# The causal mask as step rows inside the query and key stacks of a fused transformer block

## The chip, the cores and the metric

The kernel runs on one core of one Trainium2 chip, as one program. The metric is the device time of that core in microseconds (us), the median of several executions. The engines are TensorE (PE, with its weight loads as PEld), VectorE (DVE), ScalarE (ACT), GpSimd (POOL) and SyncE (SP), which issues every DMA of this kernel on one queue over 16 DMA engines.

## The reference

Eight independent sequences (a batch each) of 512 tokens and 256 features go through one block: causal self-attention, cross-attention to a second input of 512 tokens, and a GELU network. There are 16 heads of 16 features. Cut to what matters:

```
x = layer_norm(h);  q, k, v = split(x @ c_attn_w + c_attn_b)
w = q k^T / 4;      w = where(key <= query, w, -huge)         # self
h = h + softmax(w) v @ attn_proj_w + b
x = layer_norm(h);  q = x @ q_attn_w + b;  k, v = split(ctx @ x_kv_w + b)
w = q k^T / 4 + where(key <= query + 2, 0, -huge) + scorer_logits[key]   # cross
h = h + softmax(w) v @ x_proj_w + b
x = layer_norm(h);  h = h + gelu(x @ fc_w + b) @ mlp_proj_w + b
```

## The kernel before

Sixteen attentions (n = 0 to 15; self and cross of the eight batches, alternating in the middle of the run) stand one behind the other in slots X (self) and Y (cross). A slot has 48 beats: 16 heads of 3 tiles. A written plan (`PLAN`, `UNUSUAL`) says in which beat each dense product, norm and load of neighbouring batches stands; every engine walks through the same list, so its order is fixed. In each beat stand, in this order, an M tile, an S tile, perhaps PV, MT, ON, and what the plan puts there.

- **M** (L552 to L580): scores for the row maxima. The query block of 128 tokens is the weight, the keys up to the diagonal stream past it: 512, 384, 256 and 128 columns (two more for cross) for query blocks 3, 2, 1, 0. Then a second product adds the mask of the diagonal block into the same PSUM columns (L577: identity as weight, 128 or 130 columns of `mask`). M runs 18 beats ahead of S, in three PSUM banks; DVE reads each bank (L810) and gives it back.
- **S** (L581 to L598): the scores again, keys as weight, with two more rows that subtract the row maximum; ACT exponentiates (L699), POOL zeroes the masked half (L968), PV multiplies by the values.
- **MT**: the maxima of four heads are turned on PE, copied by DVE, and SP writes them into two rows of the query stack (L505); the S tiles of these heads wait for that DMA.
- **Stacks**: `q_stack` and `k_stack` (two of each, by the parity of n, each in two halves of 8 heads) hold bfloat16 parts of the queries and keys, 96 rows, loaded by SP with six DMAs of 128 KB for each half (`dq1`, `dk1`, `dq2`, `dk2`: L501). Row 96 and up: for cross three rows for the logits (against ones in the query stack), then two rows of -1 against the maxima. `rows_for_cross` (L443) writes these for n = 2 by DMAs from one-row constants, and for n = 15, the one cross attention that uses the other pair of stacks, by copying five rows of `k_stack` and three of `q_stack`.
- **Start**: SP issues all weights, then waits for POOL's constants and writes the rows of -1 (L439). The constants lie in the upper part of `inner`, which the GELU network of batch 0 later overwrites.

SP works its list in order. An MT stands in beats 7, 19, 31 and 43 of every slot, ahead of what the plan puts into the same beat.

Of the kernel before, what the change touches and what calls it, by code (L numbers as in the profile page):

```python
# [28 lines left out]
BF16 = mybir.dt.bfloat16  # L29
# [19 lines left out]
NEG = -3.0e38  # L49
STACK = 6 * HD  # L50
LAST = {"self": 0, "cross": 2}
KMAX = {"self": STACK, "cross": STACK + 3}
KALL = {kind: KMAX[kind] + 2 for kind in KMAX}

# [8 lines left out]
for _name, _n in (("ln1_g", HC), ("ln1_b", HC), ("lnx_g", HC), ("lnx_b", HC), ("ln2_g", HC),  # L63
# [46 lines left out]
    ("Y", NB - 1): """0:dk2.1 0:u.6 0:y.2 0:f.7 0:dR 2:u.7 3:G.3 5:y.3 4:R1 8:v2.0> 9:v2.1> 12:ta1.0 13:ta1.1 14:p1.0 15:p1.1 18:tx.0  # L110
# [145 lines left out]
def block_kernel(nc, x, ctx, logits, w_qkv, w_proj1, w_q2, w_kv2, w_proj2, w_fc, w_mlp, cols, rows, out):  # L256
    with ExitStack() as stack:
# [24 lines left out]
        mask = {"self": sb("mask_self", [P, P], BF16), "cross": sb("mask_cross", [P, P + 2], BF16)}  # L282
# [16 lines left out]
        key_parts = inner[0:1, 3:5, :].bitcast(BF16).rearrange("p a (b t) -> p (a b) t", t=T)  # L299
        signs_both = inner[0:3, 5, :].bitcast(BF16)  # L300
# [7 lines left out]
        q_stack = [[sb(f"q_stack_{k}{h}", [KALL["cross"], NH // 2, T], BF16) for h in range(2)] for k in range(2)]  # L308
        k_stack = [[sb(f"k_stack_{k}{h}", [KALL["cross"], NH // 2, T], BF16) for h in range(2)] for k in range(2)]
# [23 lines left out]
        const_rows_loaded = sem("const_rows_loaded")  # L333
        cross_rows_loaded = sem("cross_rows_loaded")
# [77 lines left out]
        def mask_of(kind, q):  # L412

            return mask[kind][:, 0:widths(kind)[q] - P * q]
# [11 lines left out]
        def _(sp):  # L426
# [5 lines left out]
            for dst, src in ((proj1_w, w_proj1), (kv2_w, w_kv2), (q2_w, w_q2), (proj2_w, w_proj2),  # L432
                             (fc_w, w_fc), (mlp_w, w_mlp)):
                sp.dma_start(dst[:], src.rearrange("(c p) n -> p c n", p=P)).then_inc(weights_loaded, 16)

            sp.wait_ge(consts_pool, POOL_CONSTS)
            for turn_ in range(2):
                for half in range(2):
                    sp.dma_start(k_stack[turn_][half][KMAX["self"]:KALL["self"], :, :],  # L439
                                 signs["minus"][0:2, :].unsqueeze(1).to_broadcast([2, NH // 2, T])  # L440
                                 ).then_inc(const_rows_loaded, 16)

            def rows_for_cross(n):  # L443

                if n == 2:
                    sp.wait_ge(consts_dve, DVE_CONSTS)
                for half in range(2):
                    queries, keys = q_stack[n % 2][half], k_stack[n % 2][half]
                    if n == 2:
                        for dst, src in ((keys[KMAX["cross"]:KALL["cross"], :, :], signs["minus"][0:2, :]),  # L450
                                         (queries[STACK:KMAX["cross"], :, :], signs["plus"][:])):
                            sp.dma_start(dst, src.unsqueeze(1).to_broadcast([src.shape[0], NH // 2, T])
                                         ).then_inc(cross_rows_loaded, 16)
                        for r in range(3):
                            sp.dma_start(keys[STACK + r:STACK + r + 1, :, :],
                                         key_parts[0:1, r:r + 1, :].to_broadcast([1, NH // 2, T])).then_inc(cross_rows_loaded, 16)
                    elif n == 2 * NB - 1:
                        sp.dma_start(keys[STACK:KALL["cross"], :, :], k_stack[0][half][STACK:KALL["cross"], :, :]
                                     ).then_inc(cross_rows_loaded, 16)
                        sp.dma_start(queries[STACK:KMAX["cross"], :, :], q_stack[0][half][STACK:KMAX["cross"], :, :]  # L460
                                     ).then_inc(cross_rows_loaded, 16)

            def body(like, i):
                for (name, part, blike, b, at, g), seen in ordered(like, i):
# [18 lines left out]
                    if name in ("dq1", "dk1", "dq2", "dk2"):  # L483
# [9 lines left out]
                        if name == "k2" and part == 1:  # L493
                            rows_for_cross(n)
                        src = parts[name[0]]
                        for p_, ready in ((0, hi), (1, mid), (2, lo)):
                            if ready is not hi or kind == "self":
                                sp.wait_ge(ready[name], (b + 1) * HC)
                            for r, which in enumerate(PARTS[name[0]]):
                                if which == p_:  # L500
                                    sp.dma_start(dst[r * HD:(r + 1) * HD, :, :],  # L501
                                                 src[part * P // 2:(part + 1) * P // 2, p_].rearrange("p c t -> p (c t)")).then_inc(stack_loaded[name][part], 16)
                    if name == "MT":
                        sp.wait_ge(max_rows_ready, at.n * NG + g + 1)
                        sp.dma_start(q_stack[at.n % 2][g // 2][KMAX[at.kind]:KALL[at.kind], g % 2 * GH:(g % 2 + 1) * GH, :],  # L505
                                     max_rows[:]).then_inc(max_loaded, 16)
                    if name == "m":
# [7 lines left out]
        def _(pe):  # L515
            pe.wait_ge(consts_pool, POOL_CONSTS)
# [23 lines left out]
            def body(like, i):  # L540
# [127 lines left out]
                if like == FIRST:  # L668
                    pe.wait_ge(weights_loaded, 6 * 16)
# [352 lines left out]
```

## Time and profile before

| | |
|---|---|
| three executions | 1196.74, 1196.74, 1201.37 us; median 1196.74 |
| the profiled execution | 1197.22 us, of which its span is 1195.5 |
| mean granted TensorE clock | 0.979 |
| instructions | 20,614 |
| busy: PE, DVE, ACT, POOL | 91%, 66%, 51%, 37% of the span |

The profiled execution lies 0.5 us above the median. The span has a start of some 218 us, in which the first attentions are filled in and DMAs are often full; then a pattern that repeats every 137.3 us, one batch (a self and a cross attention) in each, up to about 1041 us; then the last batch's network. "Chain" below means the profile's chain of waits: from the last instruction back, at each step to what released it, so that its pieces add up to the span.

### The profile page before, as it was taken

To read this page: it belongs to the slowest core of one execution; us is meant where nothing else is said; L and a number is where in the kernel's file an instruction comes from. 1 tells how busy PE (TensorE), PEld (TensorE's weight loads), DVE (VectorE), ACT (ScalarE), POOL (GpSimd) and SP (SyncE) were. 2 spreads that over 40 slices of the span, in tenths; PEclk is the share of its full clock that TensorE was granted. 3 is DMA by queue.
4 is the path that set the end of the run, shared out by engine and by line. 5 is a ranking of instruction groups with operands and counts; after the bars stand their busy time and mean duration, and the time that the engine had idled before them with its cause. 6 is when DMAs were issued, how large, how long until landed. Compare 5 with 4: busy or idle time off the path is not lost.

```text
span 1195.5 us, 20614 instructions
## 1 busy us (share of the span) xinstructions
PE 1089.0 (91%) x7360; PEld 655.0 (55%) x7360; DVE 789.3 (66%) x1898; ACT 611.8 (51%) x1154; POOL 440.3 (37%) x805
## 2 busy tenths in 40 slices
PE   5769889899999999999999999999899998998877
PEld 2335546464566546664566645675466645564545
DVE  3658477777776777667866777667876677565223
ACT  1136445656644574546644565545744475456422
POOL 3214443444243524235333433435332333324220
PEclk9789999999999999999999999999999999899989
DMA  8882267262524345261344536263254412400000
GB/s 234 109 123 33 45 80 117 39 87 28 88 50 72 51 72 72 51 93 28 64 58 68 72 51 93 37 83 50 48 77 63 58 29 49 59 15 2 9 9 18
DMA packets 53528, 74.16 MB, mean 62 GB/s; under 512 B 9571, under 2 KB 27939, under 8 KB 53412
## 3 DMA queue, kind: packets, MB, share of 16 engines
q1 hardware_dynamic: 53428, 72.86, 39.4%
q8 instruction: 59, 0.97, 0.4%
q14 instruction: 41, 0.34, 0.1%
HBM read 17.45 MB, written 4.19 MB: 18 GB/s over the span
## 4 chain that ended last, share of the span: by engine, by line
PE 68%; DVE 11%; ACT 8%; issue 5%; DMA 3%; SPq 2%; POOL 2%; DVEq 0%; ACTq 0%; POOLq 0%
PE dense L536 17%; PE dense L530 14%; PE pv_out L608 11%; PE max_scores L574 9%; PE scores L594 9%; DVE row_max L810 4%; PE max_scores L577 3%; PE dense L524 3%; SPq L501 2%; ACT inner L725 2%; ACT probs L699 1%; DVE rest_k L843 1%; PE dense L631 1%; DMA q_stack<-parts_q 1%; DVE rest_q L843 1%
## 5 line engine op out<-in xcount | busy, mean ns | idle before, releaser
L699 ACT ACTIVATE probs<-scores 128x512 f32<-128x512 f32 (+3 forms) x768 | 383.3, 529 | 326.6 <-PE scores L594 322.5
L810 DVE TENSOR_REDUCE row_max<-max_scores 128x1 f32<-128x512 f32 (+6 forms) x1024 | 443.7, 480 | 146.7 <-PE max_scores L577 145.1
L968 POOL TENSOR_SCALAR_AFFINE_SELECT probs<-probs 128x256 f32<-128x256 f32 x512 | 215.2, 439 | 502.6 <-ACT probs L699 502.2
L574 PE MATMUL max_scores<-k_stack,q_stack 96*128 96x512 bf16 (+7 forms) x1024 | 285.4, 305 | 17.4 <-DVE row_max L810 10.9
L594 PE MATMUL scores<-q_stack,k_stack 98*128 98x512 bf16 (+7 forms) x1024 | 266.8, 302 | 25.4 <-ACT probs L699 17.6
L608 PE MATMUL pv_out<-probs,v_ones 128*32 128x512 f32 (+6 forms) x2048 | 166.4, 442 | 0.0
L574 PEld LDWEIGHTS max_scores<-k_stack,q_stack 96*128 96x128 bf16 (+1 forms) x1024 | 100.8, 98 | 94.7 <-issue 50.2
L594 PEld LDWEIGHTS scores<-q_stack,k_stack 98*128 98x128 bf16 (+1 forms) x1024 | 89.8, 98 | 89.6 <-ACT probs L699 28.6
L536 PE MATMUL dense<-mlp_w,inner 128*128 128x256 f32 x512 | 124.0, 389 | 9.4 <-DVE rest_k L843 4.2
L530 PE MATMUL dense<-feat_b,fc_w 128*128 128x512 f32 x256 | 123.9, 610 | 2.5 <-ACT rest_k L734 1.1
L536 PEld LDWEIGHTS dense<-mlp_w,inner 128*128 128x128 f32 x512 | 95.3, 192 | 29.8 <-DVE rest_k L843 5.4
L577 PE MATMUL max_scores<-mask_self,ident_b 128*128 128x128 bf16 x512 | 100.9, 223 | 0.0
L577 PE MATMUL max_scores<-mask_cross,ident_b 128*128 128x130 bf16 (+1 forms) x512 | 100.0, 221 | 0.0
L608 PEld LDWEIGHTS pv_out<-probs,v_ones 128*32 128x32 f32 x2048 | 54.2, 110 | 77.1 <-issue 63.8
L577 PEld LDWEIGHTS max_scores<-mask_cross,ident_b 128*128 128x128 bf16 x512 | 50.6, 99 | 38.4 <-issue 21.5
L725 ACT ACTIVATE inner<-dense,col 128x512 f32<-128x512 f32 x64 | 44.1, 689 | 52.9 <-PE dense L530 52.5
L530 PEld LDWEIGHTS dense<-feat_b,fc_w 128*128 128x128 f32 x256 | 45.8, 193 | 42.2 <-issue 33.1
L577 PEld LDWEIGHTS max_scores<-mask_self,ident_b 128*128 128x128 bf16 x512 | 51.2, 100 | 30.1 <-issue 14.0
L530 PE MATMUL dense<-feat_a,qkv_w 128*128 128x512 f32 x128 | 63.8, 627 | 1.0 <-ACT feat_a L708 1.0
L536 PE MATMUL dense<-proj_w,feat_b 128*128 128x256 f32 x256 | 62.0, 386 | 1.6 <-ACT feat_b L713 1.6
L958 POOL TENSOR_TENSOR parts_q<-rest_q,parts_q 128x512 bf16<-128x512 f32 x32 | 37.8, 1182 | 69.5 <-DVE parts_q L847 69.5
L877 DVE SCALAR_TENSOR_TENSOR hidden<-dense,hidden 128x256 f32<-128x256 f32 x32 | 13.6, 424 | 66.6 <-PE dense L536 66.6
(87 smaller groups left out, 1258.1 us busy)
## 6 DMA issues: line engine op xcount, KB each, us to landing
q_stack<-parts_q SPq DMA_DIRECT2D x192, 128.0 KB, 4.9
k_stack<-parts_k SPq DMA_DIRECT2D x192, 128.0 KB, 5.7
x_in<-in_x SPq DMA_DIRECT2D x8, 512.0 KB, 8.5
x_in<-in_ctx SPq DMA_DIRECT2D x8, 512.0 KB, 8.0
hidden<-in_x SPq DMA_DIRECT2D x8, 512.0 KB, 6.1
out_y<-hidden SPq DMA_DIRECT2D x32, 128.0 KB, 1.7
fc_w<-in_w_fc SPq DMA_DIRECT2D x1, 1024.0 KB, 10.5
mlp_w<-in_w_mlp SPq DMA_DIRECT2D x1, 1024.0 KB, 15.0
```

The costliest lines, as they stand in the source:

```text
L524: last = pe.transpose(dst[:, t * P:(t + 1) * P], src[:, t, part * P:(part + 1) * P], ident[:])
L530: last = pe.matmul(dst, w[:, c, at:at + P], src[:, c, :], start=(c == 0), stop=(c == HC - 1))
L536: last = pe.matmul(dst, src[:, c, t * P:(t + 1) * P], w[:, c, at:at + H], start=(c == 0), stop=(c == chunks - 1))
L574: pe.matmul(max_scores[:, bank, c0:c0 + W[q]], queries[0:rows_, head, q * P:(q + 1) * P], keys[0:rows_, head, 0:W[q]], start=True, stop=False)
L577: last = pe.matmul(max_scores[:, bank, c0 + q * P:c0 + W[q]], ident_b[:], mask_of(at.kind, q), start=False, stop=True)
L594: last = pe.matmul(scores[:, part % EXP_BANKS, c0:c0 + w], keys[0:rows_, head, kb * P:(kb + 1) * P], queries[0:rows_, head, q0:T], start=T ...
L608: last = pe.matmul(pv_out[32 * j:32 * j + 32, q0:T], v_ones[at.n % 2][:, part, head * VW:head * VW + 32], probs[:, head % (2 * GH), c0:c0 ...
L699: nc.scalar.activation(probs[:, head % (2 * GH), c0:c0 + w], scores[:, part % EXP_BANKS, 0:w], ACT.Exp, scale=SCALE).then_inc(exp_done, 1)
L725: nc.scalar.activation(inner[:, part, :], d, ACT.Identity, bias=column("fc_b", part)).then_inc(inner_ready, 1)
L810: last = nc.vector.tensor_reduce(row_max[:, g % 2, c:c + 1], max_scores[:, part % MAX_BANKS, c0:c0 + W[q]], AX.X, ALU.max)
L958: nc.gpsimd.tensor_tensor(parts[name[0]][:, 2, part, :], rest[name[0]][:, part, :], parts[name[0]][:, 1, part, :], ALU.subtract).then_inc( ...
L968: nc.gpsimd.affine_select(out=v, in_=v, compare_op=ALU.is_ge, fill=0.0, base=q0 - kb * P + LAST[at.kind], pattern=[[0, 2], [1, P]], channe ...
```

## The change

**The mask.** The product with `mask` (L577) goes. Instead the stacks have 26 more rows ("steps") that make the mask inside the score product: 26 x 5 = 130 covers the 128 tokens of a diagonal block, each row serving five query positions with powers of two. For query blocks 1 to 3 the M product is cut in two: the columns left of the diagonal block with 99 rows, the diagonal block (128 columns, 126 in one case) with all 127 rows. Block 0 is one product of 127 rows. Self now uses the same 99 and 101 rows as cross, with three rows of zeros for the logits.

On PE at the first head of the run there stood (`max_scores` is M's PSUM tile, `mask_self` the mask):

```order
L574 MATMUL max_scores<-k_stack,q_stack 128x512
L577 MATMUL max_scores<-mask_self,ident_b 128x128
L574 MATMUL max_scores<-k_stack,q_stack 128x384
L577 MATMUL max_scores<-mask_self,ident_b 128x128
L574 MATMUL max_scores<-k_stack,q_stack 128x256
L577 MATMUL max_scores<-mask_self,ident_b 128x128
L574 MATMUL max_scores<-k_stack,q_stack 128x128
L577 MATMUL max_scores<-mask_self,ident_b 128x128
```

and now, for the same head:

```order
L604 MATMUL max_scores<-k_stack,q_stack 128x384
L607 MATMUL max_scores<-k_stack,q_stack 128x128
L604 MATMUL max_scores<-k_stack,q_stack 128x256
L607 MATMUL max_scores<-k_stack,q_stack 128x128
L604 MATMUL max_scores<-k_stack,q_stack 128x128
L607 MATMUL max_scores<-k_stack,q_stack 128x128 x2
```

The first row of the second piece is query block 3 left of its diagonal block; the last stands for blocks 1 and 0. Eight products of 1792 columns have become seven of 1280.

**The rows.** POOL makes the step patterns at the start (ten dependent selects and two copies, in front of batch 0's first norm). SP writes ten constant-row DMAs for stacks 0 at the start and ten for stacks 1 behind n = 1's last key load, the three logit rows and 26 shifted step rows for n = 2, half by half, and for n = 15 one copy of 31 rows for each half. Every query load has a seventh DMA, which puts zeros into the two maximum rows (`no_max`), since the 127-row product reads them.

On SP at the end of the run, from the last MT of attention 13 on, there stood (`hidden` is the residual of batch 7, `max_rows` an MT):

```order
L505 DMA q_stack<-max_rows 2x16x128 x2
L501 DMA k_stack<-parts_k 16x4x1024 x6
L505 DMA q_stack<-max_rows 2x16x128
L458 DMA k_stack<-k_stack 5x4096
L460 DMA q_stack<-q_stack 3x4096
L458 DMA k_stack<-k_stack 5x4096
L460 DMA q_stack<-q_stack 3x4096
L501 DMA k_stack<-parts_k 16x4x1024 x6
L468 DMA hidden<-in_x 128x4x256
L505 DMA q_stack<-max_rows 2x16x128 x2
L501 DMA q_stack<-parts_q 16x4x1024 x12
```

and now:

```order
L529 DMA q_stack<-max_rows 2x16x128 x2
L475 DMA k_stack<-k_stack 31x4096
L523 DMA k_stack<-parts_k 16x4x1024 x6
L529 DMA q_stack<-max_rows 2x16x128
L485 DMA hidden<-in_x 128x4x256
L529 DMA q_stack<-max_rows 2x16x128
L475 DMA k_stack<-k_stack 31x4096
L523 DMA k_stack<-parts_k 16x4x1024 x6
L529 DMA q_stack<-max_rows 2x16x128
L518 DMA q_stack<-no_max 2x32x128
L523 DMA q_stack<-parts_q 16x4x1024 x6
L518 DMA q_stack<-no_max 2x32x128
```

Four copies that stood together have become two, each in front of the key loads of its own half; the second stands behind the MT of beat 7 of the last Y slot (the plan's one edit, `0:dk2.1` to `8:dk2.1`).

**The weights.** `fc_w`, `proj2_w` and `mlp_w` are issued behind two MTs of n = 1 instead of at the start. PE waits for them at batch 0's second projection.

```diff
+STEP = 5
+STEPS = -(-(P - 1) // STEP)
+KSTEP = KALL + STEPS
+STEP_Q = [2.0 ** (50 - 25 * i) for i in range(STEP)]
+STEP_K = [-2.0 ** (25 * j - 52) for j in range(1, STEP + 1)]
+LOADS = {"q": 7, "k": 6}
...
-    ("Y", NB - 1): """0:dk2.1 0:u.6 0:y.2 0:f.7 0:dR 2:u.7 3:G.3 5:y.3 4:R1 8:v2.0> 9:v2.1> 12:ta1.0 13:ta1.1 14:p1.0 15:p1.1 18:tx.0
+    ("Y", NB - 1): """8:dk2.1 0:u.6 0:y.2 0:f.7 0:dR 2:u.7 3:G.3 5:y.3 4:R1 8:v2.0> 9:v2.1> 12:ta1.0 13:ta1.1 14:p1.0 15:p1.1 18:tx.0
...
+        def mask_from(kind, q):
+            return 0 if q == 0 else P * q + LAST[kind]
...
+            def constant_rows(turn_):
+                for half in range(2):
+                    queries, keys = q_stack[turn_][half], k_stack[turn_][half]
+                    for dst, src in ((queries[STACK:KMAX, :, :], signs["plus"][:]), (keys[STACK:KMAX, :, :], no_bias),
+                                     (keys[KMAX:KALL, :, :], signs["minus"][0:2, :]),
+                                     (queries[KALL:KSTEP, :, :], step_q),
+                                     (keys[KALL:KSTEP, :, :], step_k[:, LAST["cross"]:LAST["cross"] + T])):
+                        sp.dma_start(dst, src.unsqueeze(1).to_broadcast([src.shape[0], NH // 2, T])
+                                     ).then_inc(const_rows_loaded[turn_], 16)
...
                 elif n == 2 * NB - 1:
-                        sp.dma_start(keys[STACK:KALL["cross"], :, :], k_stack[0][half][STACK:KALL["cross"], :, :]
-                                     ).then_inc(cross_rows_loaded, 16)
-                        sp.dma_start(queries[STACK:KMAX["cross"], :, :], q_stack[0][half][STACK:KMAX["cross"], :, :]
-                                     ).then_inc(cross_rows_loaded, 16)
+                    sp.dma_start(keys[STACK:KSTEP, :, :], k_stack[0][half][STACK:KSTEP, :, :]).then_inc(loaded, 16)
...
+                            if name[0] == "q" and ready is hi:
+                                sp.dma_start(dst[KMAX:KALL, :, :].rearrange("r h (t p) -> r (h t) p", p=P),
+                                             no_max[:].unsqueeze(1).to_broadcast([2, NH // 2 * TB, P])
+                                             ).then_inc(stack_loaded[name][part], 16)
...
+                        if n == 1 and name == "k1" and part == 1:
+                            constant_rows(1)
...
+                        if at.n == 1 and g == 1:
+                            load(late_loaded, (fc_w, w_fc))
+                        if at.n == 1 and g == 2:
+                            load(late_loaded, (proj2_w, w_proj2), (mlp_w, w_mlp))
...
-                            pe.matmul(max_scores[:, bank, c0:c0 + W[q]],
-                                      queries[0:rows_, head, q * P:(q + 1) * P],
-                                      keys[0:rows_, head, 0:W[q]], start=True, stop=False)
-                            last = pe.matmul(max_scores[:, bank, c0 + q * P:c0 + W[q]], ident_b[:],
-                                             mask_of(at.kind, q), start=False, stop=True)
+                            m0 = mask_from(at.kind, q)
+                            if m0 > 0:
+                                pe.matmul(max_scores[:, bank, c0:c0 + m0],
+                                          queries[0:KMAX, head, q * P:(q + 1) * P],
+                                          keys[0:KMAX, head, 0:m0], start=True, stop=True)
+                            last = pe.matmul(max_scores[:, bank, c0 + m0:c0 + W[q]],
+                                             queries[0:KSTEP, head, q * P:(q + 1) * P],
+                                             keys[0:KSTEP, head, m0:W[q]], start=True, stop=True)
...
+            for n, fill in enumerate(STEP_Q):
+                pool.wait_ge(consts_pool, 7 + n)
+                nc.gpsimd.affine_select(out=one_step_q, in_=one_step_q, compare_op=ALU.not_equal, fill=fill, base=-n,
+                                        pattern=[[1, P]], channel_multiplier=-STEP).then_inc(consts_pool, 1)
...
```

## Rows read from the trace of the kernel before

**Rows 1.** The page, busy us, share of the span, instructions.

```profile
PE 1089.0 (91%) x7360; PEld 655.0 (55%) x7360; DVE 789.3 (66%) x1898; ACT 611.8 (51%) x1154; POOL 440.3 (37%) x805
```

**Rows 2.** Busy time in one period: us, engines, clock, DMA share, GB/s.

```profile
492.10:629.40 137.30, 132.04 (x919) 80.64 (x918) 99.86 (x236) 75.47 (x145) 54.68 (x99) 1.00 0.41 63
```

**Rows 3.** The chain of waits from 218 to 1041 us, shares by line.

```profile
by line: PE dense L536 18.9%; PE dense L530 15.6%; PE pv_out L608 13.2%; PE scores L594 10.0%; PE max_scores L574 9.9%; DVE row_max L810 4.0%; PE max_scores L577 3.9%; PE dense L524 3.7%; ACT inner L725 1.9%; ACT probs L699 1.6%; DVE rest_k
```

**Rows 4.** The chain within a period, pieces: start us, us, what.

```profile
504.90 0.11 PE max_scores L574
505.01 0.06 PE max_scores L577
505.07 0.06 PE max_scores L574
...
505.35 0.22 PE max_scores L574
...
507.58 0.17 PE max_scores L574
```

**Rows 5.** The page, groups: busy us, mean ns; idle before: DVE's maxima.

```profile
L810 DVE TENSOR_REDUCE row_max<-max_scores 128x1 f32<-128x512 f32 (+6 forms) x1024 | 443.7, 480 | 146.7 <-PE max_scores L577 145.1
```

**Rows 6.** Timeline of POOL at the start: start us, us, instruction.

```profile
1.25 0.51 POOL L901 MEMSET inner<- 3x512 bf16 x1
...
2.46 0.29 POOL L904 TENSOR_SCALAR_AFFINE_SELECT ident<-ident 128x128 f32<-128x128 f32 x1 [0.24 <-POOL inner L902]
...
6.93 0.24 POOL L919 TENSOR_SCALAR var_eps<-mean_var 128x4 f32<-128x4 f32 x1 [3.66 <-DVE mean_var L790]
```

**Rows 7.** Timeline of SP's queue, the first stack load.

```profile
20.82 3.84 SPq L501 DMA_DIRECT2D q_stack<-parts_q  x6
```

**Rows 8.** Windows, while only stack loads run: last, DMA share and GB/s.

```profile
24.00:26.00 2.00, 2.00 (x11) 1.58 (x10) 1.59 (x4) 0.34 (x1) 1.32 (x2) 1.00 1.07 119
```

**Rows 9.** Timeline of SP and PE: MTs and the S tiles behind them.

```profile
66.52 0.67 SPq L505 DMA_DIRECT2D q_stack<-max_rows  x1
...
73.60 0.61 PE L594 MATMUL scores<-q_stack,k_stack 98*128 98x512 bf16 x1 [5.48 <-DMA q_stack<-max_rows]
...
88.15 13.73 SPq L505 DMA_DIRECT2D q_stack<-max_rows  x2
...
93.70 0.38 PE L594 MATMUL scores<-q_stack,k_stack 98*128 98x512 bf16 x1
...
127.80 0.39 PE L594 MATMUL scores<-q_stack,k_stack 98*128 98x512 bf16 x1 [1.42 <-DMA q_stack<-max_rows]
```

**Rows 10.** DMA view, 112.5 to 114.5 us, 40 slices: GB/s, packets.

```profile
GB/s 0 0 0 0 0 0 0 0 0 0 0 0 328 0 0 0 20 41 0 41 41 0 41 20 20 41 0 41 21 0 0 0 20 20 20 41 41 20 20 20
DMA packets 29, 0.04 MB, mean 22 GB/s; under 512 B 2, under 2 KB 28, under 8 KB 28
```

**Rows 11.** DMA view, 988 to 994 us, 40 slices: busy tenths, GB/s, packets.

```profile
DMA  0000000000094050000941005000900004648008
GB/s 0 0 0 0 0 0 0 0 0 0 0 164 55 0 55 0 0 0 0 109 55 55 0 0 55 0 0 0 164 0 0 0 0 178 232 137 205 0 14 109
DMA packets 94, 0.24 MB, mean 40 GB/s; under 512 B 26, under 2 KB 26, under 8 KB 78
```

**Rows 12.** Timeline of SP's queue at the last attentions.

```profile
964.53 3.79 SPq L501 DMA_DIRECT2D k_stack<-parts_k  x6
982.01 0.65 SPq L505 DMA_DIRECT2D q_stack<-max_rows  x1
988.28 0.81 SPq L458 DMA_DIRECT2D k_stack<-k_stack  x1
...
998.70 0.65 SPq L505 DMA_DIRECT2D q_stack<-max_rows  x1
```

**Rows 13.** Timeline of PE: attention 14's first S, attention 15's first M.

```profile
988.31 0.38 PE L594 MATMUL scores<-q_stack,k_stack 101*128 101x512 bf16 x1
...
1038.83 0.39 PE L574 MATMUL max_scores<-k_stack,q_stack 99*128 99x512 bf16 x1 [0.33 <-DMA q_stack<-parts_q]
```

More of the change, by code:

```diff
@@ L332, in block_kernel @@
         consts_dve = sem("consts_dve")
-        const_rows_loaded = sem("const_rows_loaded")
-        cross_rows_loaded = sem("cross_rows_loaded")
+        ident_made = sem("ident_made")
+        late_loaded = sem("late_loaded")
+        const_rows_loaded = [sem(f"const_rows_loaded_{turn_}") for turn_ in range(2)]
+        cross_rows_loaded = [sem(f"cross_rows_loaded_{half}") for half in range(2)]
         x_loaded = sem("x_loaded")
@@ L445, in rows_for_cross @@
+            def rows_for_cross(n, half):
+                keys, loaded = k_stack[n % 2][half], cross_rows_loaded[half]
                 if n == 2:
                     sp.wait_ge(consts_dve, DVE_CONSTS)
[L447 to L452, printed above, removed]
[L453 to L461 removed]
@@ L463, in body @@
+            sp.wait_ge(consts_pool, POOL_CONSTS)
+            constant_rows(0)
             def body(like, i):
@@ L492, in body @@
                         wait(sp, scores_made, (n - 1) * BEATS - (BEATS // 2 if part == 0 else 0))
-                        if name == "k2" and part == 1:
-                            rows_for_cross(n)
+                        if name == "k2":
+                            rows_for_cross(n, part)
                         src = parts[name[0]]
@@ L594, in body @@
                             last = pe.matmul(scores[:, part % EXP_BANKS, c0:c0 + w],
-                                             keys[0:rows_, head, kb * P:(kb + 1) * P],
-                                             queries[0:rows_, head, q0:T], start=True, stop=True)
+                                             keys[0:KALL, head, kb * P:(kb + 1) * P],
+                                             queries[0:KALL, head, q0:T], start=True, stop=True)
                             c0 += w
@@ L656, in body @@
                     elif name in ("p1", "p2"):
+                        if name == "p2" and part == 0 and blike == 0:
+                            pe.wait_ge(late_loaded, 3 * 16)
                         pe.wait_ge(turned["ta1" if name == "p1" else "ta2"], (b + 1) * HC)
@@ L718, in body @@
                                 for half in range(2):
-                                    wait(act, stack_loaded[name[0] + n][half], seen(f"d{name[0]}{n}.{half}") * 96)
+                                    wait(act, stack_loaded[name[0] + n][half], seen(f"d{name[0]}{n}.{half}") * LOADS[name[0]] * 16)
                         act.wait_ge(dense_made, made)
@@ L895, in _ @@
         def _(pool):
-            nc.gpsimd.memset(ident[:], 0.0).then_inc(consts_pool, 1)
-            for kind in mask:
-                nc.gpsimd.memset(mask[kind][:], 0.0).then_inc(consts_pool, 1)
-            nc.gpsimd.memset(minus_half[:], -0.5).then_inc(consts_pool, 1)
+            nc.gpsimd.memset(ident[:], 0.0).then_inc(ident_made, 1)
+            nc.gpsimd.memset(minus_half[:], -0.5).then_inc(ident_made, 1)
+            pool.wait_ge(ident_made, 2)
+            nc.gpsimd.affine_select(out=ident[:], in_=ident[:], compare_op=ALU.not_equal, fill=1.0, base=0,
+                                    pattern=[[-1, P]], channel_multiplier=1).then_inc(ident_made, 1)
@@ new lines, in _ @@
+            for n, fill in enumerate([STEP_K[-1]] + STEP_K[:-1]):
+                pool.wait_ge(consts_pool, 7 + STEP + n)
+                compare, base, way = (ALU.is_ge, STEP - 1, 1) if n == 0 else (ALU.not_equal, -n, -1)
+                nc.gpsimd.affine_select(out=one_step_k, in_=one_step_k, compare_op=compare, fill=fill, base=base,
+                                        pattern=[[-way, P]], channel_multiplier=way * STEP).then_inc(consts_pool, 1)
+            pool.wait_ge(consts_pool, 7 + 2 * STEP)
@@ L912, in add_row @@
+            for four, one in ((step_q, one_step_q), (step_k[:, LAST["cross"]:LAST["cross"] + T], one_step_k)):
+                nc.gpsimd.tensor_copy(four.rearrange("p (t q) -> p t q", q=P),
+                                      one.unsqueeze(1).to_broadcast([STEPS, TB, P])).then_inc(consts_pool, 1)
+            pool.wait_ge(ident_made, 3)
             def add_row(dst, src, name):
```

73 lines of the change are left out of this document (35 added, 38 removed).

## The prediction

> **What bounds the kernel now.** I read the page first: PE is busy 91% of the span [rows 1], which alone says little, since its ends are modelled and its stages differ. So next the windows, cut by the 137.3 us period. In one period PE is busy 132.0 us, DVE 99.9, ACT 75.5, and the clock is full [rows 2]: in the middle of the run PE is the bound and DVE has 27% to spare. Then the chain of waits over the six periods from 218 to 1041 us, 823 us [rows 3]: the score product of M (L574) holds 9.9% of it and the mask product (L577) 3.9%, together 113.6 us. The whole of M would be 6 x 32 heads at the price of one head. That price I read from the pieces of one head where PE runs without a gap [rows 4]: 0.22, 0.17, 0.11 and 0.06 us for 512, 384, 256 and 128 columns and four masks at 0.06, so 0.80 us. 192 x 0.80 is 153.6 us, and 113.6 of it, 74%, decides the time. The rest is hidden: DVE's maxima hold 4.0% of the chain [rows 3]. The start, up to 218 us, is another matter: there the DMA engines are full for long stretches (share 1.07, [rows 8]), and the time is set by when stack loads land.
>
> **The M tiles.** After the change a head's pieces are 384+128, 256+128, 128+128 and 128 columns: 0.17+0.06, 0.11+0.06, 0.06+0.06, 0.06, together 0.58 us, 0.22 less. A 128-column piece with a weight load of its own already stands in a row of such pieces at 0.06 [rows 4], so the second weight load of the same queries should hide as the mask's did. From 218 to 964 us (5.4 periods, 173 heads) the part on the chain is 173 x 0.22 x 0.74 = 28 us. Less than nothing it can't be there, and more than 28 only if M were wholly on the chain (38). Not all of it will come: DVE's maxima take 1.73 us a head (443.7 us over 256 heads, [rows 5]) against PE's 0.58 for M, so where several beats stand without a dense product, PE will now wait for a bank. I take a quarter off: 21 us, bounds 14 and 28. The heads after 964 us give 2 more.
>
> **The start.** (a) POOL has the constants ready at some 3.3 us now and wants to start batch 0's norm at 6.93 us [rows 6], on the chain. A select takes 0.29 us, and each of the ten new ones waits for the one before it, some 0.08 more: 3.7 us. The memsets (0.51 us for 512 columns, less for 128, [rows 6]) come to 1.9, the identity to 1.5. The two copies of 512 columns the trace does not show; between the memset's 0.51 and, four times a select of 128, 1.2 us each, I take 0.85. From 0.8 us on this ends at 9.2: the norm starts 2.3 us later (1.6 to 3.0). (b) The ten constant-row DMAs for stacks 0 lie beside the norm and the first products: SP starts them at 9.2 us and issues in 0.65 us each, until 16 us; the first stack load wants the queue at 20.8 [rows 7], now some 2 us later. Taking 2.25 MB of weights out of this stretch gains nothing by itself: no product waits for them there. (c) Every query load gets a seventh DMA, 0.64 us of SP (six take 3.84, [rows 7]). Where loads set the time, once ahead of the first M and four times before 218 us, I take 0.6 + 2 x 1.0 us; 32 of them in the periods lie in SP's idle time. (d) The ten rows behind n = 1's last key load are new in front of the MT issued at 88.15 us. An MT behind full queues lands late: that of 66.5 us let S start at 73.60 [rows 9]. The rows are 16 to 208 packets of 1 KB; if a DMA uses as many engines as it has rows that divide evenly (below), the first engine gets 112 of them, at 0.1 us each (28 packets in some 1.2 us over two or three engines, [rows 10]) 11 us of work from about 88 on; the S tile that wants the MT stood at 93.70 [rows 9], so PE waits about 3.5 us (0 to 7). (e) For n = 2 eight DMAs now go half by half instead of ten together, which ends the wait of 1.42 us at 127.80 [rows 9]. (f) M's saving before 218 us: L577's pieces on the chain there are some 5 us. Sum: 2.3 + 2.6 + 3.5 - 1.4 - 5 + about 1 for a later first load is 3 us slower, bounds -2 and +9. The late weights cost nothing: the DMA engines stand idle between the two MTs concerned and batch 0's second projection.
>
> **The 31-row copies.** This is the step that decides. For n = 15 the rows of stacks 0 are copied to stacks 1. Before, they were copies of 5 and 3 rows. In the DMA view of that moment [rows 11] a slice is 0.15 us, so one packet of 8 KB is 55 GB/s and three are 164: 16 packets of 8 KB or more, one a row. The first copy's five start within 0.45 us of each other, three in the same slice; they can't be on one engine, as a slice that holds one packet shows 4 or 5 tenths of 16 engines x 0.15 us, so 1.0 to 1.2 us for one packet. The second copy's three start 1.2 us after the first's first three: the same engines again, one after the other. Before that, the 2- and 3-row DMAs for n = 2 [rows 10] show slices of 0.05 us with one or two packets of 1 KB (20 or 41 GB/s), never more: 40 packets dribble through two or three engines, where sixteen would have taken them at once. So here a DMA used as many engines as it had rows, and every load with 128 or 16 rows used sixteen: shares were always equal. 31 rows have no equal shares but one engine with 31 packets. A packet of 8 KB costs 1.07 us at the pace of the full loads (128 KB over 16 engines at 119 GB/s, [rows 8]), so a copy holds that engine 31 x 1.07 = 33 us; at 1.2 it is 37, at 1.0 31.
>
> The Trainium skill, "DMA: Bandwidth & Descriptors", section "Why a DMA increments its semaphore by 16 and not by 1", says it so: a DMA is put on the largest number of engines up to 16 that divides the slowest dimension of source and destination, always the lowest-numbered ones, and it gives 127 partitions as a case of one engine. The trace agrees for 2, 3 and 5 rows, and no row here shows a prime above 16. By that rule the 33 us stand.
>
> What waits: every later DMA needs the first engine too, and a queue works in order (the MT of 66.5 us, above). The first copy is issued where the key load of 964.53 stood [rows 12]; packets start 1.4 us after the issue (988.28 to 989.65, [rows 11, 12]), so the engine is busy from 965.9 to 999, with the six key loads behind it to 1005.5 (1.07 us each), and only then comes the MT of 982.01. S of attention 14 stood at 988.31 [rows 13]; it starts at about 1006.5: 18 us late. The second copy goes right behind the MT of 998.70 [rows 12]; from it 0.65 + 1.4 us to the first packet, 33.2 for the copy, 6.4 for the key loads, 12.8 for the twelve query loads and 1 to land are 55.5 us to attention 15's first M, which stood 40.1 us behind that MT [rows 13]: 15.4 us more. Together 34 us, between 29 (at 1.0) and 42 (at 1.2), and no other engine has work that fills it, since PE works its list in order. If the 31 rows go over all sixteen engines, two packets each, it is 2 us, hidden.
>
> **Sum**, against the profiled execution's 1197.2: -21 - 2 + 3 + 34 = +14, so 1211 us.
>
> **Rivals.** *The copies spread.* If 31 rows are dealt out in unequal shares, the 34 us are gone and the time is 1197.2 - 21 - 4 + 3 = 1175 us, faster. For it: no trace row shows an unequal number. Against it: all row counts seen got equal shares. It decides from about 20 us of copy upwards: a copy that ends before the MT behind it is needed costs nothing (23.8 us lie between 964.53 and 988.31, of which the key loads need 6.4). *PE does not get shorter.* If cutting a product in two costs what the mask cost (a second weight load of the same queries that does not hide, some 0.07 us three times a head), M saves nothing, and with the start and the copies it is 1197.2 + 3 + 34 = 1234. Against it: the mask's weight loads did hide. *DVE takes over.* If every bank is awaited, half the 28 us are lost, and it is 1218; this lies in my range.
>
> **Numbers.** One engine, 0.70; spread, 0.22; PE not shorter, 0.08. The forecast's own range is 1198 to 1224 (14 to 28 us for M, -2 to +9, 29 to 42, not all at their ends together). The range that holds eight in ten must reach into the spread case: 1174 to 1226. A measurement of this kernel tells about 0.5% (6 us) from no change. In the forecast's case it is slower by more in 0.8, the same in 0.17; spread, faster in 0.9, else the same; the third is slower. So faster 0.22, same 0.14, slower 0.64.
>
> **What would show it.** No L577-like product and M pieces of 0.58 us a head on the chain, a period of 132 to 134 us; the first norm on POOL near 9 us; S waiting for `max_rows` near 970 to 990 us for 15 us or more, and the first M of attention 15 some 55 us behind an MT, with a DMA share of about 0.06 in those stretches. Wrong I am if that share is high for 2 us only, or if the period stays at 137.

## The result and the profile after

The changed kernel takes 1184.71 us (median of 4 runs, 1183.13 to 1186.00) against 1196.74 us: ratio 0.9878, 95% interval 0.9857 to 0.9899, so 1.2% faster (the two medians alone give 1.0%). The forecast was 1211 us, slower. The profiled execution took 1183.6 us, its span is 1181.9 us.

First part 1 of the page, and then a window over one period, from one MT to the same MT two attentions later. They answer to [rows 1, 2].

```profile
PE 1050.8 (89%) x7104; PEld 631.7 (53%) x7104; DVE 795.3 (67%) x1898; ACT 605.6 (51%) x1154; POOL 447.1 (38%) x818
```

```profile
400.76:534.54 133.78, 126.41 (x890) 77.53 (x889) 100.17 (x236) 75.03 (x145) 55.64 (x100) 1.00 0.44 65
```

PE is busy 38 us less, and the period is 133.78 us, not 137.30. DVE's work in it is as before. Next the chain of waits by line, from 218 to 1028 us (the same six periods), and the pieces of one head in it. They answer to [rows 3, 4].

```profile
by line: PE dense L564 19.3%; PE dense L558 15.3%; PE pv_out L638 12.6%; PE scores L624 8.9%; PE max_scores L604 5.3%; DVE row_max L842 4.0%; PE dense L552 3.6%; PE max_scores L607 3.2%; issue 2.6%; ACT probs L731 2.5%; ACT inner L757 1.9%;
...
415.04 0.17 PE max_scores L604
415.21 0.06 PE max_scores L607
...
415.48 0.11 PE max_scores L604
415.60 0.06 PE max_scores L607
...
418.69 0.06 PE max_scores L604
418.75 0.12 PE max_scores L607 x2
```

A head's M pieces are 0.17 + 0.06 + 0.11 + 0.06 + 0.06 + 0.12 = 0.58 us, the forecast's number; M holds 8.5% of the chain, where the two lines of [rows 3] held 13.8%. DVE's maxima hold 4.0% as before: they did not take over.

Now the copies. The first rows are SP's queue at the end of the run, which answer to [rows 12]; then windows of 8 us (last columns: clock, DMA share, GB/s); then the DMA view of 3 us of the second copy, from 998 us on, when its key loads have ended on the other engines. It answers to [rows 11] (40 slices of 0.075 us).

```profile
949.80 0.63 SPq L475 DMA_DIRECT2D k_stack<-k_stack  x1
950.47 5.14 SPq L523 DMA_DIRECT2D k_stack<-parts_k  x6
967.29 0.67 SPq L529 DMA_DIRECT2D q_stack<-max_rows  x1
...
985.20 0.68 SPq L529 DMA_DIRECT2D q_stack<-max_rows  x1
985.99 0.62 SPq L475 DMA_DIRECT2D k_stack<-k_stack  x1
986.66 6.62 SPq L523 DMA_DIRECT2D k_stack<-parts_k  x6
1006.51 0.66 SPq L529 DMA_DIRECT2D q_stack<-max_rows  x1
```

```profile
958.00:966.00 8.00, 7.97 (x55) 3.63 (x59) 6.08 (x11) 5.48 (x11) 3.91 (x5) 1.00 0.07 27
```

```profile
GB/s 0 0 109 0 0 0 109 0 0 0 109 0 0 0 109 0 0 0 109 0 0 0 109 0 0 0 109 0 0 0 0 109 0 0 0 109 0 0 0 109
DMA packets 10, 0.08 MB, mean 27 GB/s; under 512 B 0, under 2 KB 0, under 8 KB 0
```

This is the reading that decides. The share of 0.07 is one engine of sixteen (1/16 is 0.06), and it lasts: 31 rows do go to a single engine, as forecast. But in these stretches that engine ends a packet of 8 KB every four slices, 0.30 us, and not every 1.07. The trace's records of single packets say more. The first copy, issued at 949.80, runs from 951.07 to 965.06 us: ten packets at 0.36 to 1.07 us, most of them while the key loads work on the other engines, then 21 at 0.31. The key loads' own packets on this engine follow until 967.05, and the MT behind them is issued at 967.29. The second copy ends at 1001.27, its key loads at 1003.28, and the next MT comes at 1006.51. Nothing waits for either. The copies agree with the Trainium skill's rule that the forecast quoted ("DMA: Bandwidth & Descriptors", "Why a DMA increments its semaphore by 16 and not by 1"): 31 rows, one engine, share 0.07.

### The profile page after: what moved, and what is told of

The parts are those of the page before. It is cut to its first block, busy times and chain, and to the rows that moved or that the text cites. A ratio compares the mean times of both kernels' runs of the same rounds, so it can differ in the third digit from the quotient of the medians.

```text
span 1181.9 us, 20170 instructions
## 1 busy us (share of the span) xinstructions
PE 1050.8 (89%) x7104; PEld 631.7 (53%) x7104; DVE 795.3 (67%) x1898; ACT 605.6 (51%) x1154; POOL 447.1 (38%) x818
## 4 chain that ended last, share of the span: by engine, by line
PE 61%; DVE 13%; ACT 10%; issue 5%; DMA 5%; SPq 3%; POOL 2%; DVEq 0%; POOLq 0%; ACTq 0%
PE dense L564 17%; PE dense L558 14%; PE pv_out L638 11%; PE scores L624 8%; DVE row_max L842 5%; PE max_scores L604 5%; PE dense L552 3%; DMA k_stack<-parts_k 3%; PE max_scores L607 3%; SPq L523 2%; ACT probs L731 2%; ACT inner L757 2%; DVE rest_k L875 1%; ACT parts_q L753 1%; DVE max_parts L851 1%
## 5 line engine op out<-in xcount | busy, mean ns | idle before, releaser
L1010 POOL TENSOR_SCALAR_AFFINE_SELECT probs<-probs 128x256 f32<-128x256 f32 x512 | 217.9, 444 | 487.1 <-ACT probs L731 486.0
L624 PE MATMUL scores<-q_stack,k_stack 101*128 101x512 bf16 (+6 forms) x1024 | 269.5, 305 | 32.5 <-ACT probs L731 23.2
L604 PE MATMUL max_scores<-k_stack,q_stack 99*128 99x384 bf16 (+5 forms) x768 | 215.3, 281 | 21.8 <-DVE row_max L842 15.4
L607 PE MATMUL max_scores<-k_stack,q_stack 127*128 127x128 bf16 (+2 forms) x1024 | 185.8, 222 | 0.0
L624 PEld LDWEIGHTS scores<-q_stack,k_stack 101*128 101x128 bf16 x1024 | 89.2, 98 | 79.4 <-ACT probs L731 44.4
L607 PEld LDWEIGHTS max_scores<-k_stack,q_stack 127*128 127x128 bf16 x1024 | 92.4, 100 | 69.5 <-issue 37.1
L604 PEld LDWEIGHTS max_scores<-k_stack,q_stack 99*128 99x128 bf16 x768 | 75.9, 99 | 96.7 <-issue 46.3
L875 DVE SCALAR_TENSOR_TENSOR rest_q<-dense,col,parts_q 128x512 f32<-128x512 f32 x32 | 24.0, 751 | 46.2 <-ACT parts_q L753 46.1
L564 PEld LDWEIGHTS dense<-proj_w,feat_b 128*128 128x128 f32 x256 | 46.6, 190 | 12.6 <-issue 3.8
```

The costliest lines, as they stand in the source:

```text
L564: last = pe.matmul(dst, src[:, c, t * P:(t + 1) * P], w[:, c, at:at + H], start=(c == 0), stop=(c == chunks - 1))
L604: pe.matmul(max_scores[:, bank, c0:c0 + m0], queries[0:KMAX, head, q * P:(q + 1) * P], keys[0:KMAX, head, 0:m0], start=True, stop=True)
L607: last = pe.matmul(max_scores[:, bank, c0 + m0:c0 + W[q]], queries[0:KSTEP, head, q * P:(q + 1) * P], keys[0:KSTEP, head, m0:W[q]], start= ...
L624: last = pe.matmul(scores[:, part % EXP_BANKS, c0:c0 + w], keys[0:KALL, head, kb * P:(kb + 1) * P], queries[0:KALL, head, q0:T], start=Tru ...
L875: nc.vector.scalar_tensor_tensor(out=rest[name[0]][:, part, :], in0=d, scalar=column(name, part), in1=parts[name[0]][:, 0, part, :], op0=A ...
L1010: nc.gpsimd.affine_select(out=v, in_=v, compare_op=ALU.is_ge, fill=0.0, base=q0 - kb * P + LAST[at.kind], pattern=[[0, 2], [1, P]], channe ...
```

## Experiments

All were timed in five rounds against the kernel before on the same chip. Differences to the changed kernel are differences of the ratios times 1197 us, and carry about 2 to 3 us of uncertainty. Where something arises within a run is read from the times of the MTs. These are of one execution each: four traces whose programs are the same up to attention 13 (the changed kernel, the split copy, the copy twice and the copy at its old place) have their first MT between 56.54 and 57.76 us, attention 2's third between 211.80 and 213.32, and attention 13's last between 948.56 and 953.09. So small differences between two traces count only where they arise between neighbouring MTs.

**The copies in two parts.**

```
-   sp.dma_start(keys[STACK:KSTEP], k_stack[0][half][STACK:KSTEP])
+   for r0, r1 in ((STACK, STACK + 16), (STACK + 16, KSTEP)):
+       sp.dma_start(keys[r0:r1], k_stack[0][half][r0:r1])
```

> Each of the two 31-row copies is sent as 16 and 15 rows. Theory 1 (the 31 rows are on one engine, but a packet holds it for 0.32 us only, and the copy ends before the MT behind it): 0 to 1.5 us shorter than the changed kernel, 1183 to 1185 us, and in the copy's stretch no long row of a share of 0.06. Theory 2 (the forecast's price, 33 us of one engine and 34 us of waiting): 30 us shorter or more, 1150 us.

1185.59 us, ratio 0.9888 (0.9872 to 0.9905): the same time as the changed kernel. The long one-engine stretch is gone, in the same window as above:

```profile
958.00:966.00 8.00, 8.00 (x59) 3.48 (x58) 6.43 (x10) 5.49 (x12) 4.25 (x5) 1.00 0.01 2
```

The packets themselves are in this window of the same run:

```profile
950.50:952.10 1.60, 1.60 (x5) 0.65 (x4) 1.47 (x4) 1.54 (x4) 0.00 (x0) 1.00 1.25 159
```

1.25 x 16 x 1.60 is 32.0 us of packet time, and 159 GB/s x 1.60 us is 254 KB, the 31 packets of 8 KB: 1.03 us each. So the same rows take 1.03 us a packet on sixteen engines at once and 0.31 on one engine alone.

Sixteen engines instead of one moved the rows earlier, and no MT moved by more than 0.3 us for it (attention 15's second group: 1056.25 us in the changed kernel, 1055.60 here; 0.46 of these 0.65 us were there at 967 us already). The 34 us of the forecast were never there.

**The copies twice.** The 31 rows once more, to a DRAM tensor, behind each copy:

```
    sp.dma_start(keys[STACK:KSTEP], k_stack[0][half][STACK:KSTEP])
+   sp.dma_start(again[half], k_stack[0][half][STACK:KSTEP])
```

> The 31 rows are copied a second time, to DRAM, right behind each of the two copies, so the lone engine has 62 packets of 8 KB in front of the MT and not 31. Theory 1 (one engine, 0.32 us a packet, everything behind it waits): the first pair ends near 977 us and not 967, the MT issued at 967 lands about 10 us late, attention 14's first S starts some 5 us later, and the time is 1188 to 1194 us. Theory 2 (33 us a copy on the path): 1215 us or more. Rival (the MT does not queue behind the copy at all): 1184 to 1186 us.

1192.38 us, ratio 0.9945 (0.9925 to 0.9964): 8 us slower than the changed kernel by the ratios, inside the band of theory 1. In the profiled execution, 9.1 us longer in its span, 4.1 of them were there at attention 13's last MT (953.09 us for 949.04), where the programs are still the same; 5.0 came behind it. PE's row is attention 14's first S, behind the MT issued at 971.36; the windows are those around it.

```profile
971.36 0.65 SPq L531 DMA_DIRECT2D q_stack<-max_rows  x1
...
981.54 0.61 PE L626 MATMUL scores<-q_stack,k_stack 101*128 101x512 bf16 x1 [4.41 <-DMA q_stack<-max_rows]
```

```profile
976.00:980.00 4.00, 1.13 (x9) 0.50 (x7) 3.63 (x6) 2.59 (x4) 0.64 (x1) 1.00 0.06 26
980.00:984.00 4.00, 2.46 (x4) 1.37 (x5) 0.07 (x1) 0.60 (x1) 0.70 (x2) 0.59 0.04 14
984.00:988.00 4.00, 3.97 (x16) 1.62 (x14) 1.99 (x5) 2.19 (x5) 0.00 (x0) 0.55 0.00 0
```

The mechanism of the forecast is there once the price is high enough: by the packets' records, the engine that the MT also needs works without a pause on the two copies from 955.14 to 978.81 us (share 0.06), on the key loads to 980.76, and then on its part of the MT to 980.99. S, which has waited 4.41 us, starts at 981.54. Behind the wait comes the clock: PE stood still for most of 976 to 982, and in the next 6 us the granted clock is near 0.5, the 1.2 GHz level, so the work there takes longer.

**The second copy at its old place in the order.**

```
-   ("Y", NB - 1): """8:dk2.1 0:u.6 ...
+   ("Y", NB - 1): """0:dk2.1 0:u.6 ...
```

> The changed kernel with the last key-stack load back at its old place in the order, ahead of the MT of attention 14's second group and not behind it, so the second 31-row copy is issued near 974 us and not at 986. Theory 1 (a copy and its key loads keep the first engine for some 15 us, and the MT behind them waits): that MT lands near 990 us, 2 to 3 us after its S tile wants it, and the time is 1186 to 1189 us; the move of the load in the order is then what hides the second copy. Rival (hidden in either place): 1184 to 1185.5 us. Theory 2 (33 us a copy): 1200 us or more.

1191.55 us, ratio 0.9919 (0.9900 to 0.9938): 5 us slower than the changed kernel by the ratios, and above the band of theory 1. In the profiled execution 3.0 us were lost ahead of the first copy, where the programs are still the same. SP's queue and PE's wait:

```profile
976.29 0.66 SPq L475 DMA_DIRECT2D k_stack<-k_stack  x1
977.00 6.60 SPq L523 DMA_DIRECT2D k_stack<-parts_k  x6
983.64 0.95 SPq L485 DMA_DIRECT2D hidden<-in_x  x1
...
996.25 0.61 PE L624 MATMUL scores<-q_stack,k_stack 101*128 101x512 bf16 x1 [5.69 <-DMA q_stack<-max_rows]
```

The MT of 986.32 lands 5.69 us too late. The one number changed in the table of the order moves the copy behind that MT, and this hides it. The 512 KB of `hidden<-in_x`, issued between the two here, have a part in the wait. The packets' records separate them: on the lone engine the copy ends at 992.01 us, the key loads at 994.01, the 32 packets of `hidden<-in_x` at 995.45 and the MT at 995.68. So 1.44 of the 5.69 us are `hidden<-in_x`, some 0.6 more are packets of the copy that were longer beside it, and the rest is the copy with its key loads.

**M as before, the rest of the change kept.**

```
-   matmul(scores[.., m0 columns], queries[0:KMAX], keys[0:KMAX, 0:m0]);  matmul(.., queries[0:KSTEP], keys[0:KSTEP, m0:W])
+   matmul(scores[.., W columns], queries[0:KMAX], keys[0:KMAX, 0:W]);    matmul(.., ident_b, zero_mask)
```

> M as before the change (one product over the whole width and the identity times a tile of 128 columns, here zeros, so the maxima are taken without the mask); every other part of the change stays. Theory 1 (three quarters of M's 0.22 us a head reach the time, and the start pays some 5 us or more for the rest of the change): 1203 to 1208 us. Rival (M gave only the 12 us that the whole change gave, and the rest of the change costs nothing): 1195 to 1198 us.

1208.61 us, ratio 1.0086 (1.0070 to 1.0101), just above the band of theory 1. So M is worth 25 us (1.0086 - 0.9878), and all the rest of the change costs 10 us. The times at which SP issues five of the MTs, and the ends of the spans, in us:

| | before | M as before | changed | rest of the change | M |
|---|---|---|---|---|---|
| attention 0, group 0 | 54.11 | 57.40 | 56.74 | +3.3 | -0.7 |
| attention 2, group 2 | 207.47 | 215.80 | 212.44 | +8.3 | -3.4 |
| attention 14, group 0 | 982.01 | 990.68 | 967.29 | +8.7 | -23.4 |
| attention 14, group 1 | 998.70 | 1009.10 | 985.20 | +10.4 | -23.9 |
| attention 15, group 1 | 1069.41 | 1080.05 | 1056.25 | +10.6 | -23.8 |
| end of span | 1195.5 | 1206.9 | 1181.9 | +11.4 | -25.0 |

The start costs 8.3 us; then five and a half periods cost 0.4 us together, and the first copy is in them (traces of one program differ by more than that over this stretch, but not by 18 us, the wait forecast there); then 1.7 us are lost between two MTs of attention 14, ahead of the second copy; behind it 0.2 us up to attention 15's MT.

**Zeros on VectorE.** The seven memsets of constants from POOL to VectorE.

> The seven constant memsets go from POOL to VectorE, ahead of its own memsets, so POOL has the step constants ready some 1.9 us earlier and starts batch 0's norm near 7 us, not 8.98. Theory 1 (the constants are on the path that sets the start, and the start is carried to the end): 1.5 to 2.1 us shorter, 1182.6 to 1183.3 us. Rival (the stack loads, not the norm, set the start): same, within 0.5 us of the changed kernel.

1183.97 us, ratio 0.9877 (0.9859 to 0.9895): the same. A miss: the norm started 0.94 us earlier only (8.04 us; the selects now waited for VectorE until 2.63), and the first MT came at 56.32, 0.4 earlier. This run shows also why tenths can't be read from medians here. Two windows of the changed kernel and then of this one:

```profile
215.00:220.00 5.00, 2.55 (x25) 1.72 (x23) 4.68 (x10) 2.55 (x6) 4.95 (x8) 1.00 0.01 2
220.00:225.00 5.00, 5.00 (x36) 2.35 (x35) 2.94 (x9) 2.95 (x6) 1.58 (x4) 1.00 0.01 3
```

```profile
215.00:220.00 5.00, 2.54 (x15) 1.73 (x15) 4.66 (x11) 1.92 (x5) 3.98 (x7) 0.76 0.02 5
220.00:225.00 5.00, 5.00 (x28) 2.08 (x27) 1.25 (x2) 2.44 (x4) 0.81 (x2) 0.55 0.00 0
```

PE idles 2.5 us in both. In one execution the clock stays at 1.00, in the other it falls to the half level behind the idle time, and the MTs there go from 1.0 us ahead of the changed kernel to 2.0 us behind.

**The start, in three steps.** First the constants off POOL's path: ScalarE makes the two copies, VectorE the memsets after its own, and the constant rows of half 1 follow batch 1's input load.

```
-   constant_rows(0)                        # ahead of everything
+   constant_rows(0, 0)                     # half 0
    ... "t1": sp.dma_start(x_in[:], x[1])
+   constant_rows(0, 1)                     # half 1
```

> The start alone: POOL keeps only the identity and the ten selects; ScalarE makes the two copies of 512 columns, VectorE the other memsets after its own; the constant rows of half 1 are issued behind the load of batch 1's input. Theory 1 (constants on POOL's path and a constant-row block in front of that input load make the first stack load 2 us late, and it is carried on): norm from about 7 us, first stack load near 20.5 us, MT of the first group near 54.3 us, and 1182 to 1183 us. Rival (the stack loads end when the DMA engines have moved them, whatever starts them): first MT less than 1 us earlier, 1184 to 1185 us.

1182.07 us, ratio 0.9848 (0.9828 to 0.9869), some 3 us under the changed kernel. POOL's norm, SP's first stack load and the first MT, in the changed kernel and in this one; they answer to [rows 6, 7]:

```profile
3.57 1.98 POOL L941 TENSOR_SCALAR_AFFINE_SELECT inner<-inner 26x128 bf16<-26x128 bf16 x5
...
7.74 1.15 POOL L950 COPY inner<-inner 26x512 bf16<-26x512 bf16 x2
8.98 0.24 POOL L961 TENSOR_SCALAR var_eps<-mean_var 128x4 f32<-128x4 f32 x1
...
22.93 3.86 SPq L523 DMA_DIRECT2D q_stack<-parts_q  x6
...
56.74 0.66 SPq L529 DMA_DIRECT2D q_stack<-max_rows  x1
```

```profile
7.05 0.24 POOL L966 TENSOR_SCALAR var_eps<-mean_var 128x4 f32<-128x4 f32 x1 [0.89 <-issue]
...
21.00 3.87 SPq L527 DMA_DIRECT2D q_stack<-parts_q  x6
...
54.91 0.67 SPq L533 DMA_DIRECT2D q_stack<-max_rows  x1
```

So norm, first load and first MT all come 1.8 to 1.9 us earlier, and 1.9 us are still there at attention 2's third group (210.57 for 212.44). The two later runs with the same start agree (first MT 54.54 and 55.42, that of attention 2 at 211.21 and 210.34), where the four traces with the old start lie above. POOL's constants and the constant rows were moved together here, so how much each gives was not separated; the zeros on VectorE alone turned 0.94 us of norm into 0.4 at the first MT.

Then attention 0's two zero-row loads with the constant rows:

```
    for half in halves:
+       if turn_ == 0: sp.dma_start(queries[KMAX:KALL], no_max)
```

> As the run on the start, and attention 0's two zero-row loads go with the constant rows, ahead of the time when SP is wanted. Theory 1 (a seventh DMA delays the first loads by 0.7 us each): 0.7 to 1.4 us better than the run on the start, 1180.8 to 1182.3 us. Rival (the engines, not SP's queue, are full there): the same as the run on the start within 0.5 us.

1183.03 us, ratio 0.9851 (0.9831 to 0.9871): no gain that the timing can tell. The first MT was 1.4 us earlier (53.47), as theory 1 has it, and attention 2's third MT still was (209.18 for 210.57); then this execution lost 3.0 us up to 239 us, where the clock fell twice, as in the run with the zeros on VectorE.

Then also the constant rows of stacks 1 behind attention 0's key loads:

```
-   if n == 1 and name == "k1" and part == 1: constant_rows(1, 0, 1)
+   if n == 0 and name == "k1" and part == 1: constant_rows(1, 0, 1)
```

> As the run before, and the ten constant-row loads of stacks 1 stand behind attention 0's key loads, near 38 us, and no longer ahead of the MT of attention 0's third group. Theory 1 (they cost that MT 2 to 3.5 us where they stood, and in the new place the DMA engines' idle stretch near 52 us hides half of their 11 us): that MT is 2 to 4 us earlier and the time 1178.5 to 1180.5 us. Rival (the first group's MT, now behind them, gives it back): first S about 4 us later, and 1182 to 1185 us.

1186.92 us, ratio 0.9886 (0.9867 to 0.9906), 4 us worse than the run before: the rival, and beyond its band. The row is attention 0's first S:

```profile
64.60 0.61 PE L632 MATMUL scores<-q_stack,k_stack 101*128 101x512 bf16 x1 [9.78 <-DMA q_stack<-max_rows]
```

It waits 9.78 us for its MT, and attention 0's third MT is 3.4 us later than in the run before (93.98 for 90.62): in front of this MT the rows cost more than where the change had put them.

**The residual's add.** The 1.7 us lost in attention 14 are one instruction. The rows are the chain of the changed kernel at that place, the add on POOL, and the same cast in the run with the copy at its old place, where `hidden<-in_x` comes later and the add with it.

```profile
980.56 1.94 DVE max_parts L851
```

```profile
980.11 2.35 POOL L955 TENSOR_TENSOR hidden<-hidden,row 128x1024 f32<-128x1024 f32 x1
```

```profile
983.58 0.17 DVE L851 CAST max_parts<-row_max 128x16 bf16<-128x16 f32 x1
```

A cast of 16 columns takes 0.17 us, or 1.94 us when POOL's add has just begun: it ends as the add ends. The kernel before has it once in each period too (1.76 us at 312.32, 449.91 and so on), but not in attention 14; the change added it there, since SP no longer stood at the key loads when it came to `hidden<-in_x`. The Trainium skill ("Trainium Architecture — The Big Picture", "What this means for kernel authors") says that VectorE and GpSimd share a pair of ports by an exclusive lock; the trace agrees, with 1.94 for 0.17 us. So the add was moved, on top of the run on the start:

```
-   ... 3:G.3 5:y.3 4:R1 8:v1.0 ...
+   ... 3:G.3 5:y.3 6:R1 8:v1.0 ...      # and in a second run 9:R1
```

> As the run on the start, and POOL's add of the first residual (2.35 us) stands two beats later in every slot that has it (beat 6, not 4). Theory 1 (VectorE's small cast that splits a group's maxima takes 1.9 us and not 0.17 because it waits for that add to end, and it stands on the chain once a period and again in attention 14): the casts above 1.5 us are gone and the time is 8 to 10 us under the run on the start, 1172 to 1175 us. Rival (the add then holds another instruction of VectorE's, or the masks behind it on POOL): within 2 us of the run on the start, 1180 to 1184 us.

1175.42 us, ratio 0.9806 (0.9787 to 0.9826).

> The same with the add at beat 9, nearer to the projection that needs it. Theory 1: as at beat 6, 1172 to 1175 us, since no group's maxima are split there. Rival: 1180 to 1184 us, or slower than that if the projection's sum now waits for the add.

1175.45 us, ratio 0.9798 (0.9778 to 0.9819). Both are faster than the changed kernel and the one before, 5 and 6 us under the run on the start by the ratios. No cast above 1.5 us is left. The period at beat 9:

```profile
695.83:828.15 132.32, 126.19 (x889) 77.61 (x888) 98.63 (x237) 74.94 (x144) 55.71 (x100) 1.00 0.44 66
```

It is 1.44 us shorter than the 133.76 of the run on the start. DVE's busy time falls by 1.56, while PE's stays: the wait that was removed was DVE's. The expected 8 to 10 us counted the 1.75 us whole in six places; 1.44 of each came, and both runs had lost 2.2 to 2.7 us to the run on the start at 238 us, ahead of the first such cast.

## Why the prediction was wrong

The sign was wrong because of one term. Step by step, with the measured number:

- M from 218 to 964 us: forecast 21 us (14 to 28), measured 20.0 (3.4 to 23.4 in the table, two single executions). The head's price (0.58 us) was right, and so was what the share on the chain and the quarter taken off give together; the two were not measured apart.
- M behind that: forecast 2, measured 0.4 by the MTs, 1.6 by the ends of the spans.
- The start: forecast +3, measured +5.0 at 212.44. Without M it is 8.3, and the steps (a) to (e) with the later first load add up to 8.0. Single steps were less good. POOL's norm stood at 8.98; the forecast says 9.2, though its terms as written (0.8, 1.5, 1.9, 3.7 and twice 0.85) add up to 9.6. The constant rows took 0.95 us each on SP, until 18.4 us and not 16. The rows of stacks 1 cost 2.2 us at attention 0's third MT (5.6 behind, where the second was 3.4 behind), not 3.5. The half-by-half rows for n = 2 gave 3.5 (5.4 to 1.9 behind) and not 1.4. M before 218 us gave 3.4, not 5.
- The 31-row copies: forecast +34, measured 0, and 1.7 from a neighbour that the forecast did not see.

The step that failed is this sentence: a packet of 8 KB "costs 1.07 us at the pace of the full loads (128 KB over 16 engines at 119 GB/s), so a copy holds that engine 31 x 1.07 = 33 us". That one engine would get all of it was right, and so was the account of what waits: the forecast said that a copy decides from about 20 us upwards, and two copies in a row, 23.7 us of packets, cost 4.41 us of waiting. But the price of a packet was read where many engines ran at once. The two views that seemed to agree on 1.0 to 1.2 us had this in common: in one all sixteen engines were full, in the other [rows 11] several packets ran side by side. A window of the kernel before over that place shows it:

```profile
989.60:991.00 1.40, 1.40 (x10) 0.69 (x9) 1.27 (x2) 1.40 (x4) 0.47 (x1) 1.00 0.34 41
```

0.34 of 16 engines x 1.40 us is 7.6 us of packet time for 41 GB/s x 1.40 us = 57 KB, seven packets: 1.09 us each, five or so at a time. In the changed kernel's window from 958 to 966 us, 0.07 x 16 x 8.00 is 9.0 us for 27 GB/s x 8.00 us = 216 KB, some 26 packets: 0.34 us each, one at a time. The split copy gives 1.03 us for the same rows. So the record of a packet that runs beside others is not what a packet costs an engine that works alone. Two of the sixteen packets of [rows 11] took only 0.33 us by their records, which slices of 0.15 us with several packets in them hide. With 0.30 us, the forecast's own sum gives 9.3 us a copy and 6.4 for its key loads, 15.7 us against the 23.8 at hand, and so nothing to wait for. Measured are 14.0 us, since the key loads beside it made ten packets longer, and 2.0 for the key loads, whose packets are of 2 KB: that the two sums agree is luck. In time this is the "copies spread" case (1175 us), though the copies did not spread. The split copy shows that the number of engines at work makes a packet long, and not the rows or their size; what the engines share there was not tried.

The result lies inside the range that was to hold eight in ten (1174 to 1226 us), but only because that range reached down for the case in which the copies spread, which did not come. In the forecast's own range (1198 to 1224) it is not.

Of the rivals, "PE does not get shorter" and "DVE takes over" fell with the 0.58 us and the 4.0% above. Two of their sums were off: with the 2 us of the main sum behind 964 us, and not 4, the spread case is 1177 us, and without M's saving the start loses its 5 us too, so the second is 1239 us and not 1234.

## What to carry to other kernels

Before a packet's price is multiplied, look at how many engines ran when it was read: a rate of all sixteen engines divided by sixteen was here too low for one alone by 3.6 (7.4 against 27 GB/s). A split of the transfer, which moves the same packets on sixteen engines, is a cheap test of it. Where one term decides the sign and its price is not shown for the case at hand, give both ends the weight: here the lower end was 0. And when a load is moved, follow what it releases on other engines: the add that came with it cost more than the copy that was feared, and moving it in every period gave 5 to 6 us, where the whole change gave 14.6 by the same ratios.

## What was not expected of the hardware

- One DMA engine alone moved 8 KB packets within SBUF every 0.30 us (27 GB/s), and SBUF to DRAM in the second copies at the same pace (share 0.06, 26 GB/s); with other engines at work a packet took 1.09 us, and 1.03 when the same rows were sent over sixteen.
- A cast of 128 x 16 on VectorE takes 0.17 us, and 1.3 to 1.9 us beside POOL's add of 1024 columns.
- With 2.5 us of idle PE in the same place, the granted clock stayed at 1.00 in one execution and fell to 0.55 in another, some 3 us of difference. Four traces of the same program up to attention 13 lie 4.5 us apart there.
